# A recommender tower: ninth one-hot table, 2-by-2 slot products in column halves, ids spread through PSUM

## The chip, the cores and the metric

The kernel runs on one core of a Trainium2 chip. The metric is device time in microseconds (us) of that core, as a median over runs; lower is better. A difference of about 2% is what a measurement of this kernel can tell from no change.

## The reference

For 512 samples the reference looks up one row in each of 26 embedding tables (128 floats a row), forms all dot products between the 26 rows and one dense vector, and runs a three-layer perceptron over the dense vector and the dot products.

```
e = jnp.stack([tbl_0[ids[:, 0]], ..., tbl_25[ids[:, 25]]], axis=1)   # 512 x 26 x 128
sd = jnp.einsum('bfd,bd->bf', e, dense_features)
ss = jnp.einsum('bfd,bgd->bfg', e, e)
z = jnp.concatenate([dense_features, sd, ss[:, iu, ju]], axis=1)     # iu, ju: pairs with f < g
h = jnp.concatenate([z, r_dense_features], axis=1)
h = jnp.maximum(h @ W_top1 + b_top1, 0.0)                            # 607 -> 512
h = jnp.maximum(h @ W_top2 + b_top2, 0.0)                            # 512 -> 256
y = h @ W_top3                                                       # 256 -> 1
```

## The kernel before

All vectors end in `vecs`, with the 128 features on the partitions and, for each of the 512 samples ("places"), 32 columns: the dense vector, the 8 `HOT` tables, the 18 `COLD` ones, 5 columns of zeros. There are two ways in.

**Hot tables** (8 small ones, 1000 or 1250 rows) are picked by products. A table lies as 125 partitions x k rows, k = 8 or 10. For each k VectorE compares the ids, which a DMA has broadcast to all partitions (`hot_ids`, 256 KB a table), with the row number of each partition (`one_hots`, L494); for two or three k of each table ScalarE makes the one-hot instead, in two steps (`distance` L622, then L630). The table is split into a rounded part `table_hi` (ScalarE, L602) and the rest `table_lo` (VectorE, L503), and `pick` (L324) multiplies both with each one-hot and sums in one bank of PSUM: 16 or 20 products of 512 columns a table. ScalarE copies the bank to its column of `vecs` (`place_pick`, L606). One-hots stand in a ring of 16, so VectorE may be about two tables ahead of TensorE.

**Cold tables** are gathered by GpSimd: 72 indirect DMAs of 128 rows (L308), into a ring of 19 buffers (`ROW_RING`). TensorE transposes them in groups of one to four (`transposes`, L350; groups listed in `TG_SIZES`), and VectorE (even groups, L519) or ScalarE (odd groups, L611) copy a group to `vecs` (`place`). `TG_AFTER` says which groups TensorE transposes after which hot table.

After the last pick the samples are worked off in 16 blocks of 32, four blocks to a tile of 128 samples. `gram` (L365) makes for every four samples one fp32 product of 4x4 slot blocks, 123 stationary columns by 104 moving ones, of which only the four diagonal 26x27 blocks are wanted. An fp32 product shows in the trace as two weight loads and two matmul passes. VectorE (L554) and ScalarE (L666) each copy two of the four diagonal strips of a block to `staging` (`read_block`). When a tile's four blocks are done, `fold` sends ten DMAs from SP (L249) that gather the wanted pairs onto the partitions of `dots`. `layer_1` of tile t (L393, L400) waits for these ten and stands in TensorE's program after `gram` of block 4t + 6; what is queued behind it, gram of the next block included, waits with it. `layer_2` (L412) and `layer_3` (L420) follow one block later each. The last two blocks (14 and 15) go from `staging` to `dots` by small selecting products (`move`, L382) instead of DMAs.

The order on every engine is the order of the code; only semaphores order engines against each other.

Of the kernel before, what the change touches and what calls it, by code (L numbers as in the profile page):

```python
# [21 lines left out]
HOT = [5, 6, 7, 16, 19, 24, 2, 3]  # L22
HOT_ROWS = [1000] * 6 + [1250] * 2
# [34 lines left out]
TG_SIZES = [1, 4, 4] * (PAIRS - 1) + [1, 4, 3, 1]  # L58
# [3 lines left out]
TG_AFTER = [[0], [1], [2], [3], [4], [5, 6], [7], [8]]  # L62
# [7 lines left out]
ID_RING = 3  # L70
# [28 lines left out]
def tg_of(block):  # L99

    return TGS - 1 if block == BLOCKS - 1 else 3 * (block // 2) + 1 + block % 2


def build(nc, ins, out):
    with ExitStack() as ctx:
# [208 lines left out]
        def _(pe):  # L314
# [109 lines left out]
            for i in range(NHOT):  # L424
# [328 lines left out]
```

## Time and profile before

| what | us |
|---|---|
| median of 3 runs | 128.54 (127.51 to 129.80) |
| the profiled execution | 123.72 |
| its span, first to last instruction | 121.9 |
| TensorE matmul busy | 98.8 (81%) |
| TensorE weight load busy | 87.0 (71%) |
| VectorE busy | 58.8 (48%) |
| ScalarE busy | 57.0 (47%) |
| GpSimd busy | 77.6 (64%) |

The span is that of one profiled execution, 1.8 us shorter than that execution's own time, and that time is 4.8 us shorter than the median of the other runs. Busy shares are averages over two very different stages, the picks up to about 54 us and the blocks after it.

### The profile page before, as it was taken

The numbers are of one execution on the slowest core, as the hardware profiler recorded it, in microseconds if no ns is written. First come the engines' busy times: TensorE is split into PE (matmuls) and PEld (weight loads), VectorE is DVE, ScalarE is ACT, GpSimd is POOL, SyncE is SP. The second block draws the span as 40 slices with busy tenths as digits, with TensorE's granted clock in tenths as the row PEclk, the third lists the DMA queues.
The fourth block names the chain that finished last, engine by engine and source line by source line (L and its number), as shares of the span: only waits on it lengthen the run. The fifth ranks groups of instructions, "written<-read, shape, count | busy, mean of one in ns | idle before, by whom it ended". The sixth has DMA issues, their size and how long they took to land.

```text
span 121.9 us, 2121 instructions
## 1 busy us (share of the span) xinstructions
PE 98.8 (81%) x784; PEld 87.0 (71%) x784; DVE 58.8 (48%) x127; ACT 57.0 (47%) x109; POOL 77.6 (64%) x81
## 2 busy tenths in 40 slices
PE   0009987999997962979999469999999968999872
PEld 0005766888885742859999469989999848997860
DVE  5229749999897885022444202552225340414030
ACT  5027858799999996042445203334323232222201
POOL 2777877888787777868777787767777773000000
PEclk9999999999999999999999999999999999999999
DMA  1799998799999921212123221233222232000000
GB/s 41 217 261 259 247 266 251 203 276 269 283 282 238 260 62 43 65 43 61 47 55 102 63 65 48 66 89 75 56 51 70 77 82 68 9 7 0 5 0 1
DMA packets 7932, 14.20 MB, mean 116 GB/s; under 512 B 3188, under 2 KB 4105, under 8 KB 7922
## 3 DMA queue, kind: packets, MB, share of 16 engines
q1 hardware_dynamic: 5618, 9.35, 29.6%
q0 software_dynamic: 2304, 4.72, 15.1%
q8 instruction: 6, 0.10, 0.3%
q14 instruction: 4, 0.03, 0.1%
HBM read 13.38 MB, written 0.00 MB: 110 GB/s over the span
## 4 chain that ended last, share of the span: by engine, by line
PE 45%; POOL 19%; SPq 11%; DMA 11%; issue 7%; ACT 4%; DVE 2%
POOL rows L308 19%; PE ps_gram L365 16%; SPq L249 11%; PE ps_gram L324 7%; DMA rows<-in_cold,gids 6%; PE ps_act L400 5%; PE ps_dve L400 4%; PE ps_tp L350 3%; DMA dots<-staging 3%; PE ps_dve L412 2%; PE ps_act L412 2%; ACT vecs L606 2%; DMA bases<-in_bases 2%; PE ps_dve L420 1%; ACT one_hot L630 1%
## 5 line engine op out<-in xcount | busy, mean ns | idle before, releaser
L308 POOL DMA_INDIRECT rows<-in_cold,gids x72 | 76.4, 1061 | 21.9 <-issue 20.7
L324 PE MATMUL ps_gram<-one_hot,table_hi 125*128 125x512 f32 x68 | 27.9, 431 | 10.4 <-ACT table_hi L602 9.4
L365 PE MATMUL ps_gram<-vecs 128*123 128x104 f32 x256 | 29.8, 271 | 0.7 <-ACT vecs L606 0.7
L365 PEld LDWEIGHTS ps_gram<-vecs 128*123 128x123 f32 x256 | 28.5, 187 | 1.4 <-ACT vecs L606 0.9
L324 PE MATMUL ps_gram<-one_hot,table_lo 125*128 125x512 f32 x68 | 27.2, 420 | 0.0
L324 PEld LDWEIGHTS ps_gram<-one_hot,table_hi 125*128 125x128 f32 x68 | 13.2, 204 | 13.7 <-issue 9.4
L494 DVE TENSOR_SCALAR one_hot<-hot_ids,row_id 125x512 fp32r<-125x512 int32 x51 | 21.2, 485 | 2.7 <-DMA hot_ids<-in_hot_ids 2.7
L666 ACT COPY staging<-ps_gram 27x208 f32<-27x208 f32 x32 | 10.4, 326 | 23.6 <-PE ps_gram L365 22.6
L554 DVE COPY staging<-ps_gram 27x208 f32<-27x208 f32 x32 | 11.7, 364 | 18.4 <-PE ps_gram L365 16.8
L324 PEld LDWEIGHTS ps_gram<-one_hot,table_lo 125*128 125x128 f32 x68 | 13.6, 202 | 3.9 <-DVE table_lo L503 0.7
L350 PE MATMUL ps_tp<-ident,rows 128*128 128x128 f32 x72 | 11.5, 275 | 4.7 <-ACT vecs L611 3.3
L350 PEld LDWEIGHTS ps_tp<-ident,rows 128*128 128x128 f32 x72 | 8.6, 142 | 6.5 <-issue 4.0
L606 ACT COPY vecs<-ps_gram 128x512 f32<-128x512 f32 x8 | 8.8, 1102 | 8.6 <-PE ps_gram L324 8.6
L503 DVE TENSOR_TENSOR table_lo<-table,table_hi 125x1024 fp32r<-125x1024 f32 (+1 forms) x8 | 10.3, 1291 | 4.0 <-ACT table_hi L602 4.0
L602 ACT CAST table_hi<-table 125x1024 fp32r<-125x1024 f32 (+1 forms) x8 | 9.0, 1122 | 6.7 <-DMA table<-in_tbl 6.7
L519 DVE COPY vecs<-ps_tp 128x512 f32<-128x512 f32 (+1 forms) x13 | 7.0, 536 | 10.3 <-PE ps_tp L350 8.3
L622 ACT ACTIVATE distance<-hot_ids,minus_row_id 125x512 f32<-125x512 int32 x17 | 11.3, 718 | 0.0
L534 DVE TENSOR_SCALAR h<-ps_dve,b 128x128 f32<-128x128 f32 x8 | 2.4, 346 | 16.0 <-PE ps_dve L400 16.0
L400 PE MATMUL ps_act<-dots,w_dots 128*128 128x128 f32 x48 | 6.4, 284 | 4.1 <-DMA dots<-staging 3.8
L630 ACT ACTIVATE one_hot<-distance 125x512 fp32r<-125x512 f32 x17 | 9.7, 621 | 0.0
L400 PEld LDWEIGHTS ps_act<-dots,w_dots 128*128 128x128 f32 x48 | 5.7, 191 | 4.7 <-DMA dots<-staging 4.1
L650 ACT ACTIVATE h<-ps_act,b 128x128 f32<-128x128 f32 x8 | 2.5, 364 | 13.2 <-PE ps_act L400 13.2
(37 smaller groups left out, 62.8 us busy)
## 6 DMA issues: line engine op xcount, KB each, us to landing
table<-in_tbl SPq DMA_DIRECT2D x6, 448.0 KB
hot_ids<-in_hot_ids SPq DMA_DIRECT2D x8, 256.0 KB, 5.1
rows<-in_cold,gids POOLq DMA_INDIRECT x72, 3.3
table<-in_tbl SPq DMA_DIRECT2D x2, 560.0 KB
w_dots<-in_w_dots SPq DMA_DIRECT2D x3, 256.0 KB
w_dense<-in_w_dense SPq DMA_DIRECT2D x1, 512.0 KB
w<-in_W_top SPq DMA_DIRECT2D x1, 512.0 KB
table<-in_tbl SPq DMA_DIRECT2D x6, 52.0 KB
```

The source lines that it names most:

```text
L249: sp.dma_start(dots[at:at + h, t % 2, 0:steps, c0:c1], staging[a0:a0 + h, t % 2, b0:b0 + steps, c0:c1]).then_inc(s_dots[t], 16)
L308: pool.indirect_dma_start(out=rows[:, g % ROW_RING, :], out_offset=None, in_=ins["cold"], in_offset=bass.IndirectOffsetOnAxis(ap=gids[:, g ...
L324: return pe.matmul(ps_pick[:, i % 2, :], part[0:KP, i % HL_RING, k * D:(k + 1) * D], one_hot[0:KP, (hot_first(i) + k) % HOT_RING, :], star ...
L350: last = pe.transpose(ps_tp[j % 2][:, k * P:(k + 1) * P], rows[:, (TG_FIRST[j] + k) % ROW_RING, :], ident[:, :])
L365: last = pe.matmul(ps_gram[0:USED, b % 2 * 2 + g // PER_BANK, c0:c0 + COLS], vecs[:, p0 * PITCH:p0 * PITCH + USED], places[:, p0:p0 + QUAD ...
L400: last = pe.matmul(ps_h1[o], w1_dots[:, j, o * P:(o + 1) * P], dots[:, t % 2, j, :], start=False, stop=(j == BAND_STEPS - 1), skip_group_c ...
L494: nc.vector.tensor_scalar(one_hot[0:KP, c % HOT_RING, :], hot_ids[0:KP, i % ID_RING, :], row_id[kt][0:KP, k:k + 1], None, ALU.is_equal).th ...
L554: last = nc.vector.tensor_copy(dst, src)
L606: nc.scalar.copy(places[:, :, 1 + i], ps_pick[:, i % 2, :]).then_inc(s_pick_placed, 1)
L622: nc.scalar.activation(distance[0:KP, n, :], hot_ids[0:KP, i % ID_RING, :], ACT.Abs, bias=minus_row_id[kt][0:KP, k:k + 1]).then_inc(s_dist ...
L630: nc.scalar.activation(one_hot[0:KP, c % HOT_RING, :], distance[0:KP, n, :], ACT.Relu, bias=1.0, scale=-1.0).then_inc(s_hot_act, 1)
L666: last = nc.scalar.copy(dst, src)
```

## The change

Six edits stand in the diff:

- Table 8 (1250 rows) becomes the ninth hot table. 17 cold tables are left, so 16 go in gathers of 8 samples x 16 tables and one in gathers of 128 samples: 17 gathers per 128 samples, 68 in all. `TG_DONE` takes the place of `TG_AFTER`; ten groups (34 gathers) are transposed before the blocks begin, which covers blocks 0 to 7.
- `gram` multiplies two samples at a time, 59 stationary columns by 52 moving ones, and writes samples 0 and 1 of four to partitions 0 to 58 and samples 2 and 3 to partitions 64 to 122. A block then takes one bank of PSUM and four blocks may be open at once (`GRAM_RING`).
- The ids of all nine tables come in one small DMA (9 x 512). For each table TensorE spreads them to two banks of PSUM with two products against `ones_row` (`spread_ids`), one for VectorE and one for ScalarE, which read their ids there.
- SP's queue begins with the ids and table 0; `gidx` and `bases` of the gathers are issued by ScalarE.
- TensorE multiplies the identity with itself four and three times before the first pick (`fill`).
- The zero columns are written partly by ScalarE; `distance` lies in `staging`.

```diff
-HOT = [5, 6, 7, 16, 19, 24, 2, 3]
-HOT_ROWS = [1000] * 6 + [1250] * 2
+HOT = [5, 6, 7, 16, 19, 24, 2, 3, 8]
+HOT_ROWS = [1000] * 6 + [1250] * 3
 NHOT = len(HOT)
...
-COLS = QUADS * FIELDS
-USED = (QUADS - 1) * PITCH + SLOTS
+PAIR_PLACES = 2
+COLS = PAIR_PLACES * FIELDS
+USED = (PAIR_PLACES - 1) * PITCH + SLOTS
 BANK = 512
+PER_ROW = BATCH // P
+GRAM_RING = 4
...
 ROW_RING = 19
-TG_SIZES = [1, 4, 4] * (PAIRS - 1) + [1, 4, 3, 1]
+SPAN_BLOCKS = SPAN // BLOCK
+TG_SPAN = 1 + SPAN_BLOCKS
+TG_SIZES = [1] + [4] * SPAN_BLOCKS
+TG_SIZES = TG_SIZES * (SPANS - 1) + TG_SIZES[:-1] + [3, 1]
 TGS = len(TG_SIZES)
 TG_FIRST = [sum(TG_SIZES[:j]) for j in range(TGS)]
-TG_AFTER = [[0], [1], [2], [3], [4], [5, 6], [7], [8]]
+TG_DONE = [1, 2, 3, 4, 6, 7, 8, 9, 10]
...
+def tg_after(i):
+    return range(TG_DONE[i - 1] if i else 0, TG_DONE[i])
...
...
         places = vecs[:, :].rearrange("d (p f) -> d p f", f=PITCH)
         ps_tp = [ps("ps_tp0", [P, BANK]), ps("ps_tp1", [P, BANK])]
-        ps_gram = ps("ps_gram", [P, 4, BANK])
+        ps_gram = ps("ps_gram", [P, GRAM_RING, BANK])
         ps_pick = ps_gram[:, 2:4, :]
+        ps_ids_dve = [ps_gram[:, 0, :], ps_gram[:, 1, :]]
         ps_act = ps("ps_act", [P, 4, P])
         ps_dve = ps("ps_dve", [P, 4, P])
+        ps_ids_act = [bank[:, :, :].rearrange("p a b -> p (a b)") for bank in (ps_act, ps_dve)]
...
         def diag(b, s):
-            src = ps_gram[PITCH * s:PITCH * s + SLOTS, b % 2 * 2:b % 2 * 2 + 2, 0:PER_BANK * COLS].rearrange(
-                "a k (g s c) -> a c k g s", g=PER_BANK, s=QUADS)[:, :, :, :, s]
+            src = ps_gram[PITCH * s:PITCH * s + SLOTS, b % GRAM_RING, 0:GROUPS * COLS].rearrange(
+                "a (g s c) -> a c g s", g=GROUPS, s=PAIR_PLACES)[:, :, :, s % PAIR_PLACES]
             col = b % PER_TILE * BLOCK + s * GROUPS
-            dst = staging[0:SLOTS, b // PER_TILE % 2, :, col:col + GROUPS].rearrange(
-                "a c (k g) -> a c k g", g=PER_BANK)
+            dst = staging[0:SLOTS, b // PER_TILE % 2, :, col:col + GROUPS]
             return dst, src
...
-                    sp.wait_ge(s_distance, act_made(i - ID_RING + 1))
-                sp.dma_start(hot_ids[:, i % ID_RING, :], ins["hot_ids"][i, :].partition_broadcast(P)
-                             ).then_inc(s_hot_ids[i], 16)
...
-            sp.dma_start(gidx[:, :], ins["gidx"]).then_inc(s_gidx, 16)
-            sp.dma_start(bases[:, :], ins["bases"]).then_inc(s_gidx, 16)
-            load_ids(0)
+            sp.dma_start(hot_ids[:, :], ins["hot_ids"]).then_inc(s_hot_ids, 16)
             load_table(0)
-            load_ids(1)
             load_table(1)
             sp.dma_start(dense[:, :, :], ins["r_dense_features"].rearrange("(t p) d -> p t d", t=TILES)
                          ).then_inc(s_dense, 16)
             for i in range(2, NHOT):
...
+            def spread_ids(i):
+                if i >= 2:
+                    pe.wait_ge(s_hot_dve, dve_made(i - 1))
+                    pe.wait_ge(s_distance, act_made(i - 1))
+                for bank in (ps_ids_dve, ps_ids_act):
+                    last = pe.matmul(bank[i % 2], ones_row[:, i, :], hot_ids_r[:, :], start=True, stop=True)
+                last.then_inc(s_ids_spread, 1)
+            def fill(n):
+                for _ in range(n):
+                    pe.matmul(ps_tp[0][:, 0:P], ident[:, :], ident[:, :], start=True, stop=True)
...
+                if b >= GRAM_RING and g0 == 0:
+                    pe.wait_ge(s_diag_dve, b - GRAM_RING + 1)
+                    pe.wait_ge(s_diag_act, b - GRAM_RING + 1)
                 for g in range(g0, g1):
-                    p0 = b * BLOCK + g * QUADS
-                    c0 = g % PER_BANK * COLS
-                    last = pe.matmul(ps_gram[0:USED, b % 2 * 2 + g // PER_BANK, c0:c0 + COLS],
-                                     vecs[:, p0 * PITCH:p0 * PITCH + USED], places[:, p0:p0 + QUADS, 0:FIELDS],
-                                     start=True, stop=True)
+                    for h in range(QUADS // PAIR_PLACES):
+                        p0 = b * BLOCK + g * QUADS + h * PAIR_PLACES
+                        at = h * PAIR_PLACES * PITCH
+                        last = pe.matmul(ps_gram[at:at + USED, b % GRAM_RING, g * COLS:(g + 1) * COLS],
+                                         vecs[:, p0 * PITCH:p0 * PITCH + USED],
+                                         places[:, p0:p0 + PAIR_PLACES, 0:FIELDS], start=True, stop=True)
...
             pe.wait_ge(s_ident, 1)
+            fill(FILLS[0])
+            pe.wait_ge(s_ones_row, 1)
+            pe.wait_ge(s_hot_ids_r, 1)
+            spread_ids(0)
+            spread_ids(1)
+            fill(FILLS[1])
             for i in range(NHOT):
                 pick(i)
+                if i + 2 < NHOT:
+                    spread_ids(i + 2)
                 if i == 0:
                     pe.wait_ge(s_dense, 16)
                     for t in range(TILES):
                         last = pe.transpose(ps_tp[1][:, t * P:(t + 1) * P], dense[:, t, :], ident[:, :])
...
-            nc.vector.memset(places[:, :, SLOTS:PITCH], 0.0).then_inc(s_pad, 1)
+            dve.wait_ge(s_ident, 1)
+            nc.vector.tensor_copy(ones_row[:, :, :], ident[0:NHOT, 0:NHOT].unsqueeze(2).to_broadcast([NHOT, NHOT, P])
+                                  ).then_inc(s_ones_row, 1)
             nc.vector.memset(dots[:, :, BAND_STEPS - 1, :], 0.0).then_inc(s_step_zero, 1)
+            nc.vector.memset(places[:, 0:P, SLOTS:PITCH], 0.0).then_inc(s_pad_dve, 1)
+            dve.wait_ge(s_hot_ids, 16)
+            nc.vector.tensor_copy(hot_ids_r[:, :], hot_ids[:, :]).then_inc(s_hot_ids_r, 1)
             dve.wait_ge(s_row_id, 2)
             def one_hots(i):
                 kt = KTS[i]
                 made = 0
-                dve.wait_ge(s_hot_ids[i], 16)
+                dve.wait_ge(s_ids_spread, i + 1)
                 for k in range(kt):
                     if k in KS_ACT[i]:
                         continue
...
                     if c >= HOT_RING:
                         dve.wait_ge(s_hot_used, c - HOT_RING + 1)
-                    nc.vector.tensor_scalar(one_hot[0:KP, c % HOT_RING, :], hot_ids[0:KP, i % ID_RING, :],
+                    nc.vector.tensor_scalar(one_hot[0:KP, c % HOT_RING, :], ps_ids_dve[i % 2][0:KP, :],
                                             row_id[kt][0:KP, k:k + 1], None, ALU.is_equal).then_inc(s_hot_dve, 1)
...
+            act.dma_start(gidx[:, :], ins["gidx"]).then_inc(s_gidx, 16)
+            act.dma_start(bases[:, :], ins["bases"]).then_inc(s_gidx, 16)
             act.wait_ge(s_row_id, 2)
             for k in (8, 10):
                 nc.scalar.mul(minus_row_id[k][:, :], row_id[k][:, :], -1.0).then_inc(s_minus, 1)
+            nc.scalar.mul(places[:, P:, SLOTS:PITCH], row_id[8][:, 0:1].unsqueeze(2).to_broadcast(
+                [P, BATCH - P, PITCH - SLOTS]), 0.0).then_inc(s_pad_act, 1)
...
-                act.wait_ge(s_hot_ids[i], 16)
+                act.wait_ge(s_ids_spread, i + 1)
                 if i >= 1:
                     act.wait_ge(s_hot_act, act_made(i))
                 for n, k in enumerate(KS_ACT[i]):
-                    nc.scalar.activation(distance[0:KP, n, :], hot_ids[0:KP, i % ID_RING, :], ACT.Abs,
+                    nc.scalar.activation(distance[0:KP, n, :], ps_ids_act[i % 2][0:KP, :], ACT.Abs,
                                          bias=minus_row_id[kt][0:KP, k:k + 1]).then_inc(s_distance, 1)
```

Three places in the order of the engines' instructions. First VectorE from its first instruction to the ninth row, before, then after; `hot_ids` lies in SBUF, `ps_gram` here is the bank of PSUM that holds the spread ids:

```order
L478 MEMSET vecs 128x512x5
L480 MEMSET dots 128x2x128
L494 TENSOR_SCALAR one_hot<-hot_ids,row_id8 125x512 x2
L503 TENSOR_TENSOR table_lo<-table,table_hi 125x1024
L494 TENSOR_SCALAR one_hot<-hot_ids,row_id8 125x512 x7
L503 TENSOR_TENSOR table_lo<-table,table_hi 125x1024
L507 COPY dense_t<-ps_tp1 128x512
L508 COPY vecs<-ps_tp1 128x16x4x8
```

```order
L511 CAST ones_row<-ident 9x1152
L514 MEMSET dots 128x2x128
L515 MEMSET vecs 128x128x5
L517 CAST hot_ids_r<-hot_ids 9x512
L531 TENSOR_SCALAR one_hot<-ps_gram,row_id8 125x512 x2
L540 TENSOR_TENSOR table_lo<-table,table_hi 125x1024
L531 TENSOR_SCALAR one_hot<-ps_gram,row_id8 125x512 x7
L540 TENSOR_TENSOR table_lo<-table,table_hi 125x1024
L544 COPY dense_t<-ps_tp1 128x512
L545 COPY vecs<-ps_tp1 128x16x4x8
```

The sequence of a table is the same; what moved is the source of the one-hots, from SBUF to PSUM, and two casts stand ahead of the first of them.

Then TensorE at its start, before, and after:

```order
L324 MATMUL ps_gram<-one_hot,table_hi 128x512 x2
L324 MATMUL ps_gram<-one_hot,table_lo 128x512 x2
```

```order
L334 MATMUL ps_tp0<-ident 128x128 x4
L329 MATMUL ps_gram<-hot_ids_r,ones_row 128x512
L329 MATMUL ps_act<-hot_ids_r,ones_row 128x512
L329 MATMUL ps_gram<-hot_ids_r,ones_row 128x512
L329 MATMUL ps_dve<-hot_ids_r,ones_row 128x512
L334 MATMUL ps_tp0<-ident 128x128 x3
L345 MATMUL ps_gram<-one_hot,table_hi 128x512 x2
L345 MATMUL ps_gram<-one_hot,table_lo 128x512 x2
```

Seven products of the identity and the spreads of tables 0 and 1 now stand ahead of the first product of table 0; the spread of table i + 2 stands behind the last product of table i.

Then TensorE from the end of the picks to `layer_2` of tile 0, before, and after:

```order
L350 MATMUL ps_tp0<-ident,rows 128x128 x4
L365 MATMUL ps_gram<-vecs 123x104 x40
L350 MATMUL ps_tp1<-ident,rows 128x128
L350 MATMUL ps_tp0<-ident,rows 128x128 x4
L365 MATMUL ps_gram<-vecs 123x104 x8
L350 MATMUL ps_tp1<-ident,rows 128x128 x4
L365 MATMUL ps_gram<-vecs 123x104 x8
L393 MATMUL ps_act<-dense_t,w1_dense 128x128 x2
L393 MATMUL ps_dve<-dense_t,w1_dense 128x128 x2
L400 MATMUL ps_act<-dots,w1_dots 128x128 x6
L400 MATMUL ps_dve<-dots,w1_dots 128x128 x6
```

```order
L371 MATMUL ps_tp1<-ident,rows 128x128 x4
L387 MATMUL ps_gram<-vecs 59x52 x112
L415 MATMUL ps_act<-dense_t,w1_dense 128x128 x2
L415 MATMUL ps_dve<-dense_t,w1_dense 128x128 x2
L422 MATMUL ps_act<-dots,w1_dots 128x128 x6
L422 MATMUL ps_dve<-dots,w1_dots 128x128 x6
L371 MATMUL ps_tp0<-ident,rows 128x128
L371 MATMUL ps_tp1<-ident,rows 128x128 x4
L387 MATMUL ps_gram<-vecs 59x52 x16
L434 MATMUL ps_dve<-h1,w2 128x128 x4
```

Blocks 0 to 6 (112 products of 59x52) now stand without a transpose between them, and `gram` of block 7 still stands behind `layer_1` of tile 0.

## Rows read from the trace of the kernel before

**Rows 1.** The page: shares of the span in the chain that ended last, by line

```profile
POOL rows L308 19%; PE ps_gram L365 16%; SPq L249 11%; PE ps_gram L324 7%; DMA rows<-in_cold,gids 6%; PE ps_act L400 5%; PE ps_dve L400 4%; PE ps_tp L350 3%; DMA dots<-staging 3%; PE ps_dve L412 2%; PE ps_act L412 2%; ACT vecs L606 2%; DMA bases<-in_bases 2%; PE ps_dve L420 1%; ACT one_hot L630 1%
```

**Rows 2.** The chain that ended last, in order of time: start, us, what

```profile
1.22 1.95 DMA bases<-in_bases
...
53.31 1.06 ACT vecs L606
...
54.42 7.14 PE ps_gram L365 x64
...
61.96 0.38 DVE staging L554
...
62.39 0.94 SPq L249
...
71.26 1.60 PE ps_act L400 x12
...
74.20 0.55 PE ps_tp L350 x5
...
101.18 1.60 PE ps_act L400 x12
...
113.20 1.60 PE ps_act L400 x12
```

**Rows 3.** Timeline, PE: two neighbouring products of table 0, and two of table 2

```profile
12.50 0.63 PE L324 MATMUL ps_gram<-one_hot,table_hi 125*128 125x512 f32 x1
...
12.93 0.63 PE L324 MATMUL ps_gram<-one_hot,table_lo 125*128 125x512 f32 x1
...
20.69 0.39 PE L324 MATMUL ps_gram<-one_hot,table_lo 125*128 125x512 f32 x1
...
20.92 0.40 PE L324 MATMUL ps_gram<-one_hot,table_hi 125*128 125x512 f32 x1
```

**Rows 4.** Timeline, DVE: one table's work

```profile
28.25 1.23 DVE L503 TENSOR_TENSOR table_lo<-table,table_hi 125x1024 fp32r<-125x1024 f32 x1
...
29.39 0.69 DVE L519 COPY vecs<-ps_tp 128x512 f32<-128x512 f32 x1
...
30.00 2.53 DVE L494 TENSOR_SCALAR one_hot<-hot_ids,row_id 125x512 fp32r<-125x512 int32 x6
```

**Rows 5.** Timeline, 0 to 10 us: start, busy, engine, line, operation

```profile
6.51 0.88 DVE L494 TENSOR_SCALAR one_hot<-hot_ids,row_id 125x512 fp32r<-125x512 int32 x2 [2.70 <-DMA hot_ids<-in_hot_ids]
...
8.27 1.04 ACT L602 CAST table_hi<-table 125x1024 fp32r<-125x1024 f32 x1 [5.93 <-DMA table<-in_tbl]
...
9.41 1.19 PE L324 MATMUL ps_gram<-one_hot,table_hi 125*128 125x512 f32 x2 [9.41 <-ACT table_hi L602]
```

**Rows 6.** By line: count, then ns min/median/max, first and last start, forms

```profile
L494 DVE TENSOR_SCALAR one_hot<-hot_ids,row_id x51: 458/478/571, 6.5 to 46.3; 125x512 fp32r<-125x512 int32 x51
...
L519 DVE COPY vecs<-ps_tp x13: 280/689/694, 21.9 to 110.2; 128x512 f32<-128x512 f32 x8, 128x128 f32<-128x128 f32 x5
...
L534 DVE TENSOR_SCALAR h<-ps_dve,b x8: 340/346/351, 74.2 to 116.5; 128x128 f32<-128x128 f32 x8
...
L503 DVE TENSOR_TENSOR table_lo<-table,table_hi x8: 1211/1226/1492, 9.3 to 43.1; 125x1024 fp32r<-125x1024 f32 x6, 125x1280 fp32r<-125x1280 f32 x2
```

**Rows 7.** Timeline, DVE and PE, 17 to 48 us

```profile
17.56 1.03 DVE L508 COPY vecs<-ps_tp 128x512 f32<-128x512 f32 x1
...
47.99 0.63 PE L350 MATMUL ps_tp<-ident,rows 128*128 128x128 f32 x4 [3.35 <-ACT vecs L611]
```

**Rows 8.** Timeline, PE: transposes and gram of a block, and `move`

```profile
65.35 0.60 PE L350 MATMUL ps_tp<-ident,rows 128*128 128x128 f32 x4
...
65.79 1.86 PE L365 MATMUL ps_gram<-vecs 128*123 128x104 f32 x16
...
107.87 0.69 PE L382 MATMUL ps_gram<-staging,select 27*32 27x32 f32 x54
```

**Rows 9.** By line, POOL: count, ns min/median/max, first and last start

```profile
L308 POOL DMA_INDIRECT rows<-in_cold,gids x72: 940/945/2022, 3.9 to 101.0; - x72
```

More of the change, by code:

```diff
@@ L69 @@
 RAW_RING = 3
-ID_RING = 3
 BAND_STEPS = 3
@@ L99, in tg_of @@
 def tg_of(block):
-    return TGS - 1 if block == BLOCKS - 1 else 3 * (block // 2) + 1 + block % 2
+    return TGS - 1 if block == BLOCKS - 1 else TG_SPAN * (block // SPAN_BLOCKS) + 1 + block % SPAN_BLOCKS
+def tg_after(i):
+    return range(TG_DONE[i - 1] if i else 0, TG_DONE[i])
 def build(nc, ins, out):
@@ L117, in build @@
         gids = sb("gids", [P, GATHERS], I32)
-        hot_ids = sb("hot_ids", [P, ID_RING, BATCH], I32)
+        hot_ids = sb("hot_ids", [NHOT, BATCH], I32)
+        hot_ids_r = sb("hot_ids_r", [NHOT, BATCH], F32R)
+        ones_row = sb("ones_row", [NHOT, NHOT, P], F32R)
         ident = sb("ident", [P, P])
@@ L128, in build @@
         minus_row_id = {k: sb(f"minus_row_id{k}", [P, k]) for k in (8, 10)}
-        distance = sb("distance", [P, 3, BATCH])
         one_hot = sb("one_hot", [P, HOT_RING, BATCH], F32R)
         staging = sb("staging", [P, 2, FIELDS, P])
+        distance = staging[:, 0, 0:3 * PER_ROW, :].rearrange("p (n a) b -> p n (a b)", n=3)
         dots = sb("dots", [P, 2, BAND_STEPS, P])
@@ L156, in build @@
         s_gids = sem("s_gids")
-        s_hot_ids = [sem(f"s_hot_ids{i}") for i in range(NHOT)]
+        s_hot_ids = sem("s_hot_ids")
+        s_hot_ids_r = sem("s_hot_ids_r")
+        s_ones_row = sem("s_ones_row")
+        s_ids_spread = sem("s_ids_spread")
         s_table = [sem(f"s_table{i}") for i in range(NHOT)]
@@ L165, in build @@
         s_minus = sem("s_minus")
-        s_pad = sem("s_pad")
+        s_pad_dve = sem("s_pad_dve")
+        s_pad_act = sem("s_pad_act")
         s_fold = sem("s_fold")
@@ L455, in _ @@
             b = BLOCKS - 2
-            transposes(TGS - 4)
-            transposes(TGS - 3)
+            while done <= tg_of(b):
+                transposes(done)
+                done += 1
             layer_1_dense(LAST - 1)
@@ L512, in one_hots @@
                         if i >= 2:
-                            for j in TG_AFTER[i - 2]:
+                            for j in tg_after(i - 2):
                                 place(j)
@@ L525, in _ @@
             for i in (NHOT - 2, NHOT - 1):
-                for j in TG_AFTER[i]:
+                for j in tg_after(i):
                     place(j)
-            done = TG_AFTER[-1][-1] + 1
+            done = TG_DONE[-1]
             dve.wait_ge(s_w2, 16 * 3)
@@ L574, in _ @@
             b = BLOCKS - 2
-            place(TGS - 4)
-            place(TGS - 3)
+            while done <= tg_of(b):
+                place(done)
+                done += 1
             read_h1(LAST - 1)
@@ L636, in _ @@
                 if i >= 2:
-                    for j in TG_AFTER[i - 2]:
+                    for j in tg_after(i - 2):
                         place(j)
@@ L640, in _ @@
             for i in (NHOT - 2, NHOT - 1):
-                for j in TG_AFTER[i]:
+                for j in tg_after(i):
                     place(j)
-            done = TG_AFTER[-1][-1] + 1
+            done = TG_DONE[-1]
             act.wait_ge(s_w1, 16 * 5)
@@ L679, in _ @@
             b = BLOCKS - 2
-            place(TGS - 4)
-            place(TGS - 3)
+            while done <= tg_of(b):
+                place(done)
+                done += 1
             read_h1(LAST - 1)
```

41 lines of the change are left out of this document (17 added, 24 removed).

## The prediction

> **What bounds the kernel now.** I read the chain that ended last first, since busy shares mix two stages. Its shares [rows 1] name POOL, PE and SP in turn, so no engine bounds the whole, and the stages have to be read apart. In the chain in time order [rows 2] the reader should see two parts. Up to 53.3 us the hot tables are picked; the last pick is copied (1.06) and the first `gram` starts at 54.42. From there the chain runs through four blocks of `gram` (7.14 for 32 products, two passes each), the copies to `staging` (to 62.34), ten DMAs issued one by one from 62.39, and `layer_1` of tile 0, which starts at 71.26 and ends at 74.20 (2.94). The same loop of gram, copies, ten DMAs and `layer_1` comes three times, with `layer_1` of tile 2 at 101.18 and of tile 3 at 113.20; the span ends at 121.9. TensorE works almost throughout after 54 us, but the DMAs end last before tile 0 and tile 2.
>
> In the first stage three engines run side by side at about the same pace. TensorE's products stand 0.23 apart once it runs at its upper level, 2.4 GHz (20.69 to 20.92), and 0.43 apart before, the pace of 1.2 GHz [rows 3]: 16 products and four transposes (0.11 each, worked out in part 3) are 4.2 us a table. VectorE takes 28.25 to 32.53 for the same table, 4.3 us [rows 4]. So the picks have no slack on VectorE, which is what matters for this change.
>
> **Part 1, the start.** Before, VectorE's first one-hot waits until 6.51 for its broadcast ids, ScalarE until 8.27 for table 0, and TensorE starts at 9.41 [rows 5]. Afterwards the ids are 18 KB, first in SP's queue. A small DMA whose issue began at about 0.74 ends, like `bases` [rows 2], some 2 us after issue, near 3.2. VectorE casts `ones_row` (1152 elements; an estimate from the 1.23 of 1024 elements in [rows 6]: 1.4 at the most), clears two pieces and casts the ids, all by about 4.2. The spread of table 0 is two products at the slow pace, 0.43 + 0.63 [rows 3], so one-hots start near 5.3. Table 0 no longer stands behind 256 KB of ids: its 500 KB landed 1.76 after them (8.27 less 6.51), so 256 KB are 0.9 us, and it is issued 1 us earlier; it lands a little after 6. ScalarE's added zeroing (1920 elements; its 1024-element cast took 1.04, so 1.9) ends by about 5.1, hidden by the wait for table 0, and would cost its length otherwise. The seven `fill` products fall before table 0 is rounded. Gain at the start: 1.2 us on VectorE, more on TensorE.
>
> **Part 2, the one-hots.** The diff turns VectorE's source from SBUF to PSUM. From SBUF one took 478 ns and they stand 0.41 apart (six in 2.53) [rows 4, 6]. From PSUM, the copy of 512 columns took 689, of 128 columns 280, so 1.07 ns a column; from SBUF the one-hot's 478 cannot hold 512 columns at that price. The nearest operation, TENSOR_SCALAR from PSUM with 128 columns, took 346 [rows 6]; 384 more columns make it 757. Neighbours overlap by 0.07 to 0.08 (478 against 410; 0.69 against the 0.61 between 29.39 and 30.00 [rows 4]). So one costs between 0.60 (as fast as the copy) and 0.75 (no overlap); I take 0.67, nearest to the row of the same operation. VectorE's list is 7 + 5 x 6 + 3 x 7 = 58 one-hots x 0.67 = 38.9; nine `table_lo` (1.23 or 1.49 less overlap: 6 x 1.14 + 3 x 1.41 = 11.1); the two dense copies (0.6 + 1.03 less overlap [rows 7], 1.5); four placements (0.2 + 3 x 0.61 = 2.0). That is 53.5, from 5.3 to 58.8. Before, the same list was 51 x 0.41 + 9.7 + 1.5 + 1.6 = 33.7 from 6.51, but its last one-hot started at 46.3 [rows 6], so 6 us were waits for TensorE and ScalarE. These waits go: a table of 8 now costs VectorE 6 x 0.67 + 1.14 + half a placement, 5.5, against TensorE's 4.2 + 2 x 0.23 for the spread, 4.7. **VectorE becomes the bound of the picks**, and the ninth table, the spreads and the 3.35 us stall of [rows 7] are hidden under it. ScalarE's `distance` from PSUM costs at most what it did.
>
> Behind the last VectorE one-hot come eight products of the ninth table (1.9 + 0.2) and `place_pick` (1.06): first gram at 58.8 + 2.1 + 1.1 = **62.0**, against 54.42, so +7.6. With 0.60 it is 57.9, with 0.75, 66.6.
>
> **Part 3, gram.** A pass of 123 x 104 stands 0.107 behind the last: (1.86 - 0.27) / 15 [rows 8]. A 128 x 128 pass stands 0.11, (0.60 - 0.27) / 3, so weight columns set the pace, 0.87 ns each. A block is 16 passes, 1.72. Afterwards it is 32 passes of 59 x 52, in two halves of the array's columns. If the halves ran one after the other, 32 x 0.054 = 1.73 and nothing is won. The row that decides is `move`: 54 passes of 32 columns, written to four quarters in turn, start within 0.69 - 0.19 = 0.50, 9.3 ns each [rows 8], where one after the other at 0.87 ns a column they need 28 each. So parts of the array work side by side. For two halves I take 16 x 0.054 = 0.87 a block; `move` scaled by columns (four in 37 ns) would give 1.1. Gain 0.85 a block. The copies to `staging` keep their 208 columns; two of 0.38 a block on VectorE [rows 2] hide under 0.87.
>
> The Trainium skill (TensorEngine Tiling (Array Packing), Tiling Modes) says that changing the tiling mode drains TensorE. No row here prices that; if each change cost a pass's 0.27, about ten changes on the path would add 2.7 us. I leave it out of the sum.
>
> **Part 4, the chain from the first gram on.** To `layer_1` of tile 0: 4 x 0.87 + 0.78 + 8.92 (62.34 to 71.26) = 13.2, instead of 16.8. To that of tile 2 there are two rounds of `layer_1` 2.94, five transposes 0.55, gram 0.87, copies 0.8, DMAs 8.9, which is 14.0 each: 41.1, instead of 46.8. From there to tile 3 it was 12.0, less two blocks 10.3; the rest, 8.7, is unchanged. Sum 60.1, against 67.5: **-7.4**. TensorE's other work fits between: it needs about 8.6 of each 14.
>
> **Part 5, the wait that appears.** Seven blocks and the dense part take TensorE 7 x 0.87 + 0.9 = 7 us, but `layer_1` of tile 0 may start at 13.2. So TensorE idles 6 us there. What that does to its clock: after idling until 9.41 it ran at the lower level until past 12.93; after an idle stretch of 3.35 (until 47.99 [rows 7]) it stayed at the upper one. Six microseconds lie between. At the lower level the 24 passes of `layer_1` take up to 24 x 0.11 = 2.6 more, and what follows it a little. I think this likelier than not and take 2.5; the ends are 0 and 3.2, half of the 6.4 us or so that the slow pace lasted at the start.
>
> The Trainium skill (TensorE: Matmul & The Clock Gate, HAM oscillation) holds that idle gaps return the engine to half rate. By it the wait costs the 2.5; without it the sum is 2.5 less.
>
> **Gathers.** In the blocks each took GpSimd 0.94 and the next began 0.3 later; among the picks up to 2.02 [rows 9]. 68 x 1.25 from 3.9 end near 89; the ring makes gather 53 wait for the transposes behind `layer_1` of tile 0 (78), so the last begins near 97 and lands near 100, while its transpose is due near 110. Four fewer gathers are worth nothing here, and this cover is 10 us deep.
>
> **Sum.** 62.0 + 60.1 + 2.5 = 124.6 of span, 126.4 with the 1.8 around it, against 123.7: +2.7. The median of the runs stands 4.8 above the profiled execution; scaled by 126.4 / 123.7 it is **131.3**.
>
> **Rivals.**
> - The clock stays up through the 6 us wait: 128.8, level. For it: the 3.35 us stall without effect.
> - Reading ids from PSUM costs VectorE nothing, and TensorE bounds the picks: 78 x 2 x 0.233 + 7 spreads of 0.47 + 38 transposes from about 6.9 end near 51, first gram near 52.5, so 121.8, faster. Against it: every 512-column PSUM row is 0.69. In the middle, 0.60 a one-hot gives 127.2.
> - The halves of the array don't overlap: blocks stay 1.73, gram's 7.4 is lost and the idle wait with it: 128.5 + 7.6 = 136.
> - The ninth table lets the end come earlier by fewer gathers: it would need GpSimd on the late path, where it has 10 us to spare.
>
> **Chances.** Forecast (VectorE bound, clock drops) 0.5; clock stays 0.2; PSUM reads cheap or nearly so 0.17; halves one after the other 0.08; the rest, 0.05, anywhere. Within the forecast the price of a one-hot spreads the time from 127 to 136, mostly 129 to 133. The range 124.5 to 135 leaves out the cheapest PSUM read and the serial halves. A difference of 2% is what a measurement can tell: slower by more 0.43 (most of the forecast, the serial halves), within 0.38, faster 0.19.
>
> **What would show it.** One-hots of 0.74 each and VectorE busy nearly without a gap from 5 to 59 us; first gram near 62; blocks 0 to 3 in 3.5; an idle TensorE of 6 us ahead of `layer_1`, and its 24 passes in 5 us with a granted clock of half. The forecast is wrong if one-hots stand under 0.6 apart, if gram takes 1.7 a block, or if the picks wait for a table or a gather.

## The result, and the profile after

| | before | after |
|---|---|---|
| median of 20 runs, us | 127.80 (124.21 to 130.02) | 128.02 (126.96 to 131.32) |
| the profiled execution, us | 123.72 | 128.77 |
| its span, us | 121.9 | 127.0 |

The ratio of the medians is 1.002, that is no difference. The ratio of the quickest, undisturbed runs alone is 1.023 (interval 1.015 to 1.031), but unchanged code compared with itself in that way gave 0.978 (0.969 to 0.988; e8 below). So it is open whether the change costs 2%, and this document takes "level within 2%". The prediction was 131.3, with a range of 124.5 to 135.

The page of the changed kernel first: busy time, granted clock by slices (tenths of full speed), chain by line [rows 1].

```profile
PE 107.4 (85%) x1088; PEld 84.8 (67%) x1088; DVE 76.8 (60%) x135; ACT 63.0 (50%) x116; POOL 69.1 (54%) x77
...
PEclk9999999999999999999999955999999998599999
...
PE ps_gram L345 32%; SPq L261 15%; PE ps_gram L387 6%; PE ps_act L422 6%; PE ps_dve L422 6%; DMA dots<-staging 4%; PE ps_tp L371 4%; PE ps_gram L329 3%; DVE staging L591 2%; PE ps_dve L434 2%; PE ps_act L434 1%; PE ps_tp L334 1%; DVE ones_r
```

The chain no longer runs through POOL's gathers [rows 1], and VectorE has 18 us more work. Two dips of the clock are new; the page of before has none.

The timeline at the start, VectorE, ScalarE, GpSimd and TensorE [rows 5]:

```profile
5.52 1.41 DVE L531 TENSOR_SCALAR one_hot<-ps_gram,row_id 125x512 fp32r<-125x512 f32 x2 [1.45 <-PE ps_act L329]
5.52 1.04 ACT L644 CAST table_hi<-table 125x1024 fp32r<-125x1024 f32 x1 [0.19 <-DMA table<-in_tbl]
...
5.93 1.10 POOL L316 DMA_INDIRECT rows<-in_cold,gids  x1 [0.30 <-POOL gids L308]
...
7.49 1.20 PE L345 MATMUL ps_gram<-one_hot,table_hi 125*128 125x512 f32 x2
```

One-hots start 1.0 earlier and TensorE's products 1.9 earlier. The gathers start at 5.93 instead of 3.9 [rows 9].

One-hots by line [rows 6], and one table on VectorE's timeline [rows 4]:

```profile
L531 DVE TENSOR_SCALAR one_hot<-ps_gram,row_id x58: 709/730/752, 5.5 to 58.4; 125x512 fp32r<-125x512 f32 x58
```

```profile
25.30 1.20 DVE L540 TENSOR_TENSOR table_lo<-table,table_hi 125x1024 fp32r<-125x1024 f32 x1
26.43 4.03 DVE L531 TENSOR_SCALAR one_hot<-ps_gram,row_id 125x512 fp32r<-125x512 f32 x6
```

Six one-hots take 4.03 instead of 2.53, so they stand (4.03 - 0.73) / 5 = 0.66 apart. The windows show VectorE without a gap. (A line has the stretch, its length, the busy us of PE, PEld, DVE, ACT and POOL with their instruction counts, the granted clock, the DMA share and GB/s.)

```profile
20.00:58.50 38.50, 36.95 (x158) 24.75 (x156) 38.50 (x55) 31.30 (x47) 29.66 (x30) 1.00 0.52 142
```

TensorE is busy for 36.95 of the same 38.50, so the two engines are close to each other.

The chain in order of time [rows 2]:

```profile
62.44 3.70 PE ps_gram L387 x128
...
66.97 0.94 SPq L261
...
73.86 2.12 DMA dots<-staging
76.02 2.93 PE ps_act L422 x12
78.95 1.83 PE ps_dve L422 x12
80.78 0.55 PE ps_tp L371 x5
81.32 1.03 PE ps_gram L387 x32
...
91.84 1.60 PE ps_act L422 x12
...
105.71 1.64 PE ps_act L422 x12
107.35 2.57 PE ps_dve L422 x12
109.92 1.32 PE ps_gram L387 x32
...
118.25 1.60 PE ps_act L422 x12
```

The first gram starts at 62.44, 8.0 later; four blocks take 3.70 instead of 7.14. From the first gram to the end it is 64.6 instead of 67.5. Sum: +5.1, the difference of the two spans. `layer_1` of tile 0 takes 2.93 and 1.83 instead of 1.60 and 1.34, and the second half of that of tile 2 takes 2.57 instead of 1.34. Windows on those two places show why:

```profile
70.50:76.00 5.50, 0.00 (x0) 0.00 (x0) 0.00 (x0) 0.00 (x0) 3.83 (x5) 0.73 0.31 79
73.30:80.20 6.90, 4.18 (x21) 4.18 (x22) 0.00 (x0) 0.62 (x2) 1.89 (x2) 0.53 0.13 32
107.50:110.90 3.40, 3.40 (x38) 3.17 (x38) 0.61 (x2) 0.51 (x2) 0.00 (x0) 0.55 0.07 14
```

A granted clock of 0.53 and 0.55 is the lower of the two levels, 1.2 GHz, for nearly all of the stretch. TensorE stands still ahead of both places (6.2 and 2.94 us), and the profile's waits name the DMAs of `fold` (us in total, times, longest):

```profile
PE ps_act L422 <- DMA dots<-staging: 10.5, 3, 6.2
```

The profiled execution of before has no such stretch after the picks; its granted clock over the span is 0.999. Of the 20 executions of after none had more than 0.973.

### The profile page after: what moved, and what is told of

Same layout as the page of the kernel before. It is cut to its first block, busy times and chain, and to the rows that moved or that the text cites. A ratio compares the mean times of both kernels' runs of the same rounds, so it can differ in the third digit from the quotient of the medians.

```text
span 127.0 us, 2746 instructions
## 1 busy us (share of the span) xinstructions
PE 107.4 (85%) x1088; PEld 84.8 (67%) x1088; DVE 76.8 (60%) x135; ACT 63.0 (50%) x116; POOL 69.1 (54%) x77
## 4 chain that ended last, share of the span: by engine, by line
PE 66%; SPq 15%; DVE 6%; DMA 4%; issue 3%; ACT 2%; POOL 1%; POOLq 0%; ACTq 0%; DVEq 0%
PE ps_gram L345 32%; SPq L261 15%; PE ps_gram L387 6%; PE ps_act L422 6%; PE ps_dve L422 6%; DMA dots<-staging 4%; PE ps_tp L371 4%; PE ps_gram L329 3%; DVE staging L591 2%; PE ps_dve L434 2%; PE ps_act L434 1%; PE ps_tp L334 1%; DVE ones_row L511 1%; PE ps_gram L404 1%; ACT table_hi L644 1%
## 5 line engine op out<-in xcount | busy, mean ns | idle before, releaser
L316 POOL DMA_INDIRECT rows<-in_cold,gids x68 | 67.9, 999 | 26.0 <-issue 18.9
L531 DVE TENSOR_SCALAR one_hot<-ps_gram,row_id 125x512 fp32r<-125x512 f32 x58 | 38.9, 731 | 1.5 <-PE ps_act L329 1.5
L345 PE MATMUL ps_gram<-one_hot,table_hi 125*128 125x512 f32 x78 | 33.1, 443 | 1.2 <-DVE one_hot L531 1.2
L345 PE MATMUL ps_gram<-one_hot,table_lo 125*128 125x512 f32 x78 | 30.3, 407 | 0.0
L345 PEld LDWEIGHTS ps_gram<-one_hot,table_hi 125*128 125x128 f32 x78 | 14.7, 198 | 9.5 <-DVE one_hot L531 7.1
L345 PEld LDWEIGHTS ps_gram<-one_hot,table_lo 125*128 125x128 f32 x78 | 15.3, 197 | 2.8
L387 PE MATMUL ps_gram<-vecs 128*59 128x52 f32 x512 | 16.5, 221 | 0.7 <-ACT vecs L648 0.7
L422 PE MATMUL ps_act<-dots,w_dots 128*128 128x128 f32 x48 | 7.8, 322 | 10.8 <-DMA dots<-staging 10.5
L387 PEld LDWEIGHTS ps_gram<-vecs 128*59 128x59 f32 x512 | 15.1, 136 | 2.6 <-issue 1.5
L672 ACT ACTIVATE one_hot<-staging 125x512 fp32r<-125x512 f32 x20 | 11.3, 623 | 0.0
L422 PE MATMUL ps_dve<-dots,w_dots 128*128 128x128 f32 x48 | 7.8, 327 | 0.0
```

The source lines that it names most:

```text
L316: pool.indirect_dma_start(out=rows[:, g % ROW_RING, :], out_offset=None, in_=ins["cold"], in_offset=bass.IndirectOffsetOnAxis(ap=gids[:, g ...
L345: return pe.matmul(ps_pick[:, i % 2, :], part[0:KP, i % HL_RING, k * D:(k + 1) * D], one_hot[0:KP, (hot_first(i) + k) % HOT_RING, :], star ...
L387: last = pe.matmul(ps_gram[at:at + USED, b % GRAM_RING, g * COLS:(g + 1) * COLS], vecs[:, p0 * PITCH:p0 * PITCH + USED], places[:, p0:p0 + ...
L422: last = pe.matmul(ps_h1[o], w1_dots[:, j, o * P:(o + 1) * P], dots[:, t % 2, j, :], start=False, stop=(j == BAND_STEPS - 1), skip_group_c ...
L531: nc.vector.tensor_scalar(one_hot[0:KP, c % HOT_RING, :], ps_ids_dve[i % 2][0:KP, :], row_id[kt][0:KP, k:k + 1], None, ALU.is_equal).then_ ...
L672: nc.scalar.activation(one_hot[0:KP, c % HOT_RING, :], distance[0:KP, n, :], ACT.Relu, bias=1.0, scale=-1.0).then_inc(s_hot_act, 1)
```

## The experiments

Each of the three batches of runs shares a chip and its runs of before: medians 127.54 for the first (e0, e1, e2, e4), 128.50 for the second (e3, e5, e7, e8), 127.39 for the third (e6, e9, e10, e11).

**e0, the changed kernel again, nothing edited.**

> The changed kernel itself, unedited, beside the runs it is to be compared with. Every theory expects a span of 125 to 127.5 us; what differs is whether the kernel before, on the same chip, spreads over several us from run to run while this one does not.

Measured 128.49 (127.71 to 130.33), beside 123.33 to 129.39 for before on the same chip: both spread, before more. The profiled execution is the longest of them, 130.33 with a span of 128.4 (above the 125 to 127.5 that were expected) and a granted clock of 0.947:

```profile
61.86 3.70 PE ps_gram L387 x128
...
75.50 2.93 PE ps_act L422 x12
78.42 2.56 PE ps_dve L422 x12
...
105.92 2.93 PE ps_act L422 x12
108.85 2.56 PE ps_dve L422 x12
```

Both slow places are there again, each at its full price: 2.93 + 2.56 instead of 1.60 + 1.34, that is 2.55 a place.

**e8, the kernel before again, nothing edited.** Is the spread of before also the clock?

> The kernel before, unedited, to see one of its usual executions: the first profile took 123.7 us, while the median of its runs is 127.5 to 127.8. If TensorE's clock explains the spread, this profile shows a stretch at the lower level behind one of its waits (3.35 us ahead of the last pick, 2.7 ahead of layer_1 of tile 0) and a time of 125 to 129; if it shows the upper level throughout and still 127 us, the spread has another cause.

Measured 126.83 (125.20 to 129.69), 0.978 (0.969 to 0.988) of its own other runs. The profiled execution has span 127.9 and clock 0.947. Its chain, against [rows 2]:

```profile
41.46 6.11 PE ps_gram L324 x20
...
55.64 7.14 PE ps_gram L365 x64
...
73.07 2.93 PE ps_act L400 x12
76.00 2.56 PE ps_dve L400 x12
...
105.50 2.57 PE ps_act L400 x12
108.07 2.00 PE ps_dve L400 x12
```

Before loses its clock at the same two places, and once more in the picks: behind a wait of 2.1 us for a gather, 20 products take 6.11, where the next 20 take 4.67. The profile on which the prediction rests was of an execution in which it had not. Now compare equal clocks, 0.947 in both: e8's span is 55.6 + 72.3 = 127.9, e0's 61.9 + 66.5 = 128.4. The picks are 6.2 longer (e8's first gram is 1.2 later than that of [rows 2]), the rest is 5.7 shorter, and the change is level. The single runs of all batches say the same: at a clock of 0.971 to 0.973 before takes 126.8 to 128.2 (7 runs) and after 127.0 to 127.3 (4); at 0.957 to 0.960 the medians are 128.2 for before (18 runs) and 128.3 for after (20). At 0.946 and 0.947 after is a little behind, 130.2 to 131.3 (4) against 129.4 and 129.7. Of the two, only before has runs at 0.985 and above (123.3 to 126.6), and these alone make the ratio of 1.023. That before has 10 such runs of 37 and after none of 28 may itself be an effect of the longer waits; no run here separates it from chance between executions.

**e1, VectorE copies the ids of a table once to SBUF and makes its one-hots from there.**

```diff
                 dve.wait_ge(s_ids_spread, i + 1)
+                nc.vector.tensor_copy(ids_near[0:KP, i % 2, :], ps_ids_dve[i % 2][0:KP, :]).then_inc(s_ids_near, 1)
+                dve.wait_ge(s_ids_near, i + 1)
...
-                    nc.vector.tensor_scalar(one_hot[0:KP, c % HOT_RING, :], ps_ids_dve[i % 2][0:KP, :],
+                    nc.vector.tensor_scalar(one_hot[0:KP, c % HOT_RING, :], ids_near[0:KP, i % 2, :],
```

> VectorE copies the spread ids of each table once from PSUM to SBUF and makes its one-hots from there. Theory (VectorE's reads from PSUM set the pace of the picks): one-hots fall from 0.66 apart to 0.41, a table of 8 from 5.4 us to 4.5 on VectorE, TensorE binds at 4.7; first gram near 55.5 instead of 62.4, the whole 6 to 7 us shorter. Rival (the ninth table's and the spreads' products on TensorE set it): first gram within 1 us of 62.4 and no gain. The gathers would slow a little, 2.0 us at the longest, under one-hots from SBUF.

Measured 126.59 (126.24 to 127.29). The cure of VectorE worked (by line), and yet the first gram comes at 61.26, not 55.5. The expectation's rival (within 1 us of 62.4) was nearer. Chain:

```profile
L535 DVE TENSOR_SCALAR one_hot<-staging,row_id x58: 446/476/657, 6.2 to 54.4; 125x512 fp32r<-125x512 f32 x58
```

```profile
31.73 5.86 DMA rows<-in_cold,gids
...
37.96 5.28 PE ps_gram L347 x16
...
43.90 0.59 PE ps_tp L373 x4
44.48 4.66 PE ps_gram L347 x20
...
61.26 3.70 PE ps_gram L389 x128
```

```profile
38.00:43.30 5.30, 5.30 (x17) 3.93 (x17) 3.21 (x7) 2.25 (x6) 4.11 (x4) 0.68 0.91 263
```

TensorE now waits 2.1 us for a gather that was 5.86 us under way; behind the wait a pick of 16 products takes 5.28 at a granted clock of 0.68, where those of after take about 4. After that it runs without a gap: 4.66 for 20 products, 0.59 for a group's transposes and about 0.65 for a spread. My account of after ("VectorE binds") holds: in its last pick TensorE's pairs of products stand 0.66 apart, VectorE's pace, and that pick takes 5.58 there and 4.68 here. But what is next was 0.6 to 1.2 us behind (61.26 against 61.86 and 62.44) and not 6 or more: gathers, and then TensorE itself. The gathers start at 5.85 here, 2 us later than before: the DMA of `bases`, which the change issues from ScalarE beside that of table 0, takes 4.00 instead of 1.95 [rows 2]. Whether that matters was not run by itself. Of the 1.9 us between the medians of e0 and e1, the picks account for no more than 1.2.

**e2, the ninth table is gathered again (8 hot tables, the groups shifted to fit).**

```diff
-HOT = [5, 6, 7, 16, 19, 24, 2, 3, 8]
-HOT_ROWS = [1000] * 6 + [1250] * 3
+HOT = [5, 6, 7, 16, 19, 24, 2, 3]
+HOT_ROWS = [1000] * 6 + [1250] * 2
...
-TG_DONE = [1, 2, 3, 4, 6, 7, 8, 9, 10]
+TG_DONE = [1, 2, 3, 4, 5, 7, 8, 9]
```

> Eight tables picked and 18 gathered again, all else as changed. Theory: VectorE loses seven one-hots (4.6) and a table_lo (1.4), first gram near 56.4, the whole 6 us shorter, since the four more gathers lie beside other work. Rival (gathers bind the end, and the ninth table pays for itself): first gram earlier all the same, but the last transposes wait for gathers and the end moves by less than 2 us.

Measured 122.04 (120.96 to 122.49), first gram at 56.18, span 120.2. The ninth table costs 6 us and nothing is given back for the four gathers saved. This is the largest single term of the change, and as expected. So the rest of the change is a gain: with eight tables every run lies below every run of before in the same batch (122.04 against 127.54 at the medians), although the ids are still read from PSUM.

**e3, the changed kernel with 4-by-4 products again.** The diff of `gram` turned round.

> The 4x4 products of before put back into the changed kernel, all else as changed. Theory (halves of the array work side by side, but part of the gain is lost to the clock): blocks 1.7 us instead of 0.93, first gram at 62 as before the edit, layer_1 of tile 0 starts 16.8 behind it instead of 13.6 and runs in 2.9; the whole 1.5 to 4 us longer than the changed kernel, 130 to 132. Rival (gram's time lies beside the ten DMAs anyway): within 1 us of the changed kernel.

Measured 133.59 (132.27 to 134.40), 1.038 (1.027 to 1.049) of before, span 132.4. Chain:

```profile
61.74 7.14 PE ps_gram L387 x64
...
78.37 2.93 PE ps_act L422 x12
```

The halves are worth 5.1 to 5.6 us (133.59 less 128.49 or 128.02), more than the expected 4: the clock was down at `layer_1` of tile 0 here too (2.93 and 2.56, not the 2.9 in all that was expected), so the longer wait ahead of it had not added a loss. At tile 2 this profile runs at the upper level (1.60 and 1.34), where those of after don't.

**e7, the kernel before with the column halves alone.** The same diff the other way.

> The kernel before with gram in column halves alone. Theory: the picks stay as they were, first gram near 54.5 to 56, blocks 0.93 instead of 1.72, then the same loop as in the changed kernel with its waits; 121 to 124 us, 3 to 5% under the kernel before. Rival (halves give nothing on this path): within 1 us of the kernel before.

Measured 125.89 (123.88 to 127.73). First gram at 58.23 in the profiled execution (its picks fell behind too), four blocks in 3.70, end at 124.8, clock 0.945. The halves alone bring 2.6 us at the medians, about half of what they bring in after and less than the 4.5 or more that was expected. That profile loses clock at both `layer_1` places (2.93 + 2.56 and 1.81 + 2.56), and its four runs have clocks of 0.931 to 0.958, lower than most of before. The one at 0.958 is 123.88, where before has a median of 128.2: at equal clock the gain is about 4, of one run.

**e4 and e9, identity products in the waits ahead of `layer_1`:** 26 and 14 ahead of tiles 0 and 2 (e4); 26, 10 and 14 ahead of tiles 0, 1 and 2 (e9). The diff is that of e9.

```diff
+WARM = [26, 10, 14]
...
                     layer_1_dense(t)
+                    fill(WARM[t], t)
                     layer_1(t)
```

> 26 and 14 products of the identity stand in the two waits ahead of layer_1 of tile 0 and of tile 2. Theory (the idle waits drop TensorE's clock, and that costs time on the path): granted clock full to the end, layer_1 of tile 0 in 2.9 instead of 4.8 us, of tile 2 in 2.9 instead of 4.2, gram of block 14 in 0.95 instead of 1.3; the whole 3 to 3.4 us shorter. Rival (the slow stretch lies beside other work, or the products delay layer_1): no change or up to 1 us longer.

> Products of the identity (26, 10, 14) in all three waits ahead of layer_1. With the first and third filled, one stretch at the lower level was left, behind the wait ahead of tile 1. Theory (each stretch costs what its products lose on the path): granted clock 1.0, the three layer_1 in 2.9 each, the whole 3 to 4.5 us shorter than the changed kernel, 123.5 to 125. Rival (other waits take over, DMAs among them): still above 126.5.

e4 measured 127.71 (127.14 to 128.01), e9 126.18 (125.60 to 127.45). In e4 `layer_1` of tile 0 was quick, and the dip moved to tile 1, behind a wait of 2.7 us for a transfer that landed 3.25 after its last issue:

```profile
75.37 1.60 PE ps_act L423 x12
76.97 1.34 PE ps_dve L423 x12
...
87.45 3.25 DMA dots<-staging
90.75 2.16 PE ps_act L423 x12
92.91 2.42 PE ps_dve L423 x12
```

In e9 every `layer_1` takes 2.95 or less and the granted clock is 0.998 or 1.0 in eight of ten runs, but its last 14 products themselves delay tile 2:

```profile
101.59 3.13 PE ps_tp L335 x28
104.72 1.40 PE ps_act L423 x12
```

From the first gram to the end it is 62.2 here, 64.6 in after and 66.5 in e0. At the medians e9 gains 1.8 to 2.3 (from 128.02 or 128.49), less than the 3 to 4.5 expected; since its products cost something themselves, the clock loss of a typical run of after is at least that.

**e5, the layers of tiles 0 and 1 stand one block later on TensorE, VectorE and ScalarE.**

```diff
-                if b % PER_TILE == 2 and t >= 0:
+                if b % PER_TILE == 3 and t >= 0:
                     layer_1_dense(t)
                     layer_1(t)
...
-                if b % PER_TILE == 3 and t >= 0:
-                    layer_2(t)
-                if b % PER_TILE == 0 and t >= 1:
-                    layer_3(t - 1)
+                if b % PER_TILE == 0 and t >= 1:
+                    layer_2(t - 1)
+                if b % PER_TILE == 1 and t >= 1:
+                    layer_3(t - 1)
```

> layer_1, layer_2 and layer_3 of tiles 0 and 1 stand one block later on every engine, so that gram of block 7 (and 11) is ahead of the wait for the ten DMAs instead of behind it. Theory (the end is set by the loop gram, copies, ten DMAs, layer_1, and the gathers have 10 us to spare): the DMAs of tile 1 follow those of tile 0 at once, layer_1 of tile 2 starts near 93 instead of 105.7, where gathers end, and the whole is 10 to 13 us shorter, 115 to 118. Rival (gathers or TensorE's own work bind just behind that loop): less than 3 us gained.

Measured 120.92 (120.59 to 121.56), ratio to before 0.945 (0.937 to 0.952), span 118.6. From 60 us on its waits show one for `fold`, against three of 10.5 in total in after:

```profile
PE ps_act L422 <- DMA dots<-staging: 4.7, 1, 4.7
```

The chain stays on TensorE from 75.64 to 109.56, with `layer_1` of tile 1 at 89.78, of tile 2 at 99.20. Tile 2 was at 105.71 in after, so 6.5 us came from here. The blocks had become short and the order had not been changed with them: the halves save TensorE 16 x 0.7 = 11 us of work, e3 shows 5.1 to 5.6 of them in the time, and much of the rest went into waits for the ten DMAs (10.5 us in after, 6.0 in e3). I expected tile 2 at 93 and a time of 115 to 118; TensorE's own work binds before that.

**e6, no identity products at the start (`FILLS = [0, 0]`).**

> The changed kernel without its seven products of the identity at the start. Theory (VectorE sets the pace of the picks from 5.5 us on): TensorE comes to its upper level later, near 14 to 16 us instead of 10 to 12, the first tables' products stand 0.43 apart for longer, and first gram moves by less than 1 us; the time stays within 1 us of 128.0. Rival (a warm TensorE is what brings the early start): first gram and the end 1.5 to 3 us later.

Measured 128.32 (127.84 to 129.32), first gram at 62.13. The seven products bring nothing: VectorE bounds the picks, so TensorE's speed at the start is hidden.

**e10, e2 and e5 together. e11, the same with 18 identity products ahead of `layer_1` of tile 0.**

> Eight tables, with layer_1, layer_2 and layer_3 of tiles 0 and 1 one block later. Theory (the picks end 6 us earlier, and behind layer_1 of tile 0 TensorE's own work binds): the two gains add up, 7 + 6 us under the changed kernel, 114 to 116. Rival (72 gathers, the last of which lands near 101, now bind): 116 to 120, with TensorE waiting for rows in the last blocks.

> The same with 18 products of the identity in the wait ahead of layer_1 of tile 0. Theory: that layer_1 runs in 2.9 instead of 4.4 to 5.5 us and the mean granted clock is 1.0; since TensorE's own work follows without a gap, all of it, 1.5 to 2.5 us, comes off the end. Rival (the gathers bind behind it): less than 0.5 us.

e10 measured 120.35 (119.25 to 120.85), 0.955 (0.940 to 0.971) of before; e11 120.77 (119.56 to 122.36). Alone, e2 and e5 brought 6.3 and 7.4 us against some 128.3 (between 128.02 and 128.49); both together would be 114.6. They do not add up; the chain of e10 names the gathers, which start no earlier (at 6.4) and of which there are four more:

```profile
79.30 0.94 POOL rows L316
...
81.79 0.95 POOL rows L316
83.04 2.49 DMA rows<-in_cold,gids
85.57 1.12 PE ps_tp L371 x4
86.69 1.78 PE ps_gram L387 x32
```

From 89.78 on e10's chain stands where that of e5 stands (`layer_1` of tiles 1 and 2 at 89.78 and 99.20 in both). e11 shows the same row of gathers, and its 18 products brought nothing: TensorE waits 4.0 us for a gather there, and `layer_1` of tile 1 runs slowly behind it (1.98 instead of 1.34). e10, e11 and e5 are 5 to 6% under before and can't be told apart.

## Why the prediction was right, and where it was wrong

The measured time lies in the range, but that says little: the range is 10 us wide, and the class with the highest chance, slower by more than 2%, was not shown. What follows goes by the steps.

**Right by the trace.** Part 1: one-hots from 5.52 (5.3 predicted), ids cast and spread as described. Part 2: one-hots 0.66 apart (0.67), VectorE without a gap, the last starting at 58.4, first gram at 62.44 (62.0). e2 confirms the ninth table as the main part of it, and e1 that VectorE bound it, though narrowly. Part 3: the column halves do run side by side; 128 passes in 3.70 are 28.9 ns each, where 59 columns one after the other need 51 at [rows 8]'s pace (the prediction's 0.054 a pass is half of 0.107; 59 x 0.87 is 0.051). A block is 0.925 in a row and 1.03 between other work, against 0.87. The Trainium skill's drain at a change of tiling mode (TensorEngine Tiling (Array Packing), Tiling Modes) was left out; the rows bound it here: if entering and leaving the halves costs d and each block p, then d + 4p = 3.70 and d + p = 1.03, so d is 0.14 us, the tail of the last pass included. Part 4: `layer_1` of tile 0 at S + 13.6 (13.2), S being the first gram. Part 5: TensorE idle for 6.2 us ahead of it, then the lower clock, +1.8 (2.5).

**Wrong, in the trace: the second place.** Part 5 let the clock fall once. It fell again in `layer_1` of tile 2, +1.3 there and +0.3 in the block behind it. Part 4 also took 1.7 off the stretch from tile 2 to tile 3 for two shorter blocks; without the dip it is 10.97 (e1, 104.75 to 115.72) instead of 12.02, so 1.05 came off. Together the end came at S + 64.6 and not at S + 62.6. The prediction took from [rows 7] that a standstill of 3.35 us leaves the clock alone. e4 had it fall behind 2.7 us, e1 and e8 behind 2.1, e8 in the picks of unchanged code. One row in one execution was read as a property of the chip. (The Trainium skill's "HAM oscillation", TensorE: Matmul & The Clock Gate, that gaps bring half rate back, agrees with this trace at 0.53 and 0.55; it was applied to one gap instead of to all.)

**Wrong, and the larger error: the last step, "scaled by 126.4 / 123.7".** It carried a profiled execution of 123.7 to a median of 128.5 by a factor, as though the 4.8 between them were spread evenly over the work. e8 shows that they are for the most part clock losses, at the very waits that Part 5 prices: its span is 6.0 longer than that of [rows 2], of which 2.55 and 1.63 are in `layer_1` of tiles 0 and 2, 1.2 in the picks and 0.6 in a transfer that landed later. So the loss was in the median of before already, and the 2.5 for it was added a second time. Without it, the prediction's own terms +7.6 and -7.4 give 128.5 + 0.2 = 128.7; measured were 128.02 (20 runs) and 128.49 (e0). The 2.5 fits the profiled execution and is wrong against the median. e8 against e0, at equal clock, shows it: +6.2 and -5.7.

**The rivals.** "The clock stays up" gave a level result, which is what came, but by another way: the clock fell in both kernels. "PSUM reads cheap" and "halves one after the other" are refuted, one by 0.66 a one-hot against 0.41 from SBUF [rows 4], the other by 3.70 for four blocks. But what the first of these two would give, TensorE bounding the picks with the first gram at 52.5, was far too early: with VectorE relieved (e1) it is 61.26. So the prediction, 62.0 against 52.5, laid 9.5 us on the ids in PSUM where e1 shows 0.6 to 1.2, and the ninth table 6 (e2). That the first gram was forecast within 0.4 all the same is partly luck: another bound lay just beneath it. The prediction also left out that gathers might come too late during the picks (2.1 us, and the slower clock behind it), the slow first pick (5.48 for 16 products), and that a group's transposes with the spread take 1.24 and not 0.9 (20.50 to 21.74 in the chain of after). The fourth rival, an earlier end by fewer gathers, is refuted by e2, where four more gathers cost nothing.

**Not settled.** Spreading the ids by products replaced 2 MB of broadcasts; whether the gathers gain from that was not run by itself, nor was table 0 first in the queue. GpSimd waits 6.8 us for its ring in after, 5.6 of them until 81.16, behind `layer_1` of tile 0, as the prediction had it; no chain of after or e0 names the gathers, but that of e10 does.

## What to carry to other kernels

Before one execution is taken as the base of a sum, see whether its granted clock is that of the median's runs; a term that the typical run already pays must not be added again. When blocks of work get shorter, move what waits for their results further back in the order: here the layers one block later brought another 7 us. And an engine relieved by a fix is worth only the distance to the next one: ask for that distance before pricing the fix.

## What the runs showed of the hardware

- VectorE's compare of 125x512 takes 730 ns from PSUM and 476 from SBUF, 0.66 and 0.41 apart. One copy per table (e1, 0.68) saves VectorE six or seven times 0.25 less the copy.
- Two fp32 products on column halves overlap almost fully: 28.9 ns a pass, with 25.7 for perfect overlap (half of 51).
- The same standstills cost the clock in some executions and not in others: before ran 123.3 at a granted clock of 1.0 and 129.4 at 0.946. The dips here follow waits of 2.1 (e1, e8) to 6.2 us and cost 1.3 (`layer_1` of tile 2 in after) to 2.6 at the place; a wait of 3.35 [rows 7] had none behind it.
- The granted clock does not tell all: from 5.5 to 10 us the windows of after show 1.00, and its products there take 0.63 each and stand 0.43 apart, the slow pace of [rows 3].
- Keeping TensorE busy at the waits ahead of tiles 0 and 2 (e4) moved the dip to tile 1; all three together (e9) held the clock in eight of ten runs.
